# Scores, value and output products: the products of high parts issued ahead of those with a low part, each with its own wait

**Profiler page.** How to read it: one execution, slowest core, us unless ns; L and a number is a source line. 1 busy time by engine, 2 the same in 40 slices (tenths; PEclk the granted TensorE clock), 3 DMA queues, 4 the chain that set the end, 5 groups by cost and what they waited for, 6 DMA issues and landing times. The chain is left out here.

```text
span 1620.4 us, 27755 instructions
## 1 busy us (share of the span) xinstructions
PE 1517.6 (94%) x7754; PEld 1208.0 (75%) x7770; DVE 1225.8 (76%) x2052; ACT 1015.2 (63%) x2590; POOL 893.4 (55%) x698
## 2 busy tenths in 40 slices
PE   5899999999999999999999999999999999869997
PEld 4778787877777778878787877777778778655553
DVE  6777777787777778777777787777778777776886
ACT  4666667666666666666666666666666666554443
POOL 4555555465555555555555465555555555244775
PEclk9999999999999999999999999999999999989998
DMA  6001010111010010102010111010010101520322
GB/s 208 20 21 49 27 49 26 36 33 41 26 49 26 24 44 19 55 19 100 26 49 26 36 34 41 26 49 26 27 41 19 55 19 36 209 95 27 108 96 95
DMA packets 82292, 81.51 MB, mean 50 GB/s; under 512 B 5008, under 2 KB 58256, under 8 KB 82128
## 3 DMA queue, kind: packets, MB, share of 16 engines
q1 hardware_dynamic: 82256, 81.09, 15.4%
HBM read 70.58 MB, written 10.49 MB: 50 GB/s over the span
## 5 line engine op out<-in xcount | busy, mean ns | idle before, releaser
L1027 POOL TENSOR_TENSOR prob<-prob,rinv 128x512 f32<-128x512 f32 x128 | 133.8, 1045 | 324.5 <-DVE rinv L792 324.5
L440 PE MATMUL bank<-xn_hi,w_hi 128*128 (+1 forms) x768 | 306.0, 398 | 3.9 <-DVE rot_a L760 2.4
L440 PE MATMUL bank<-xn_lo,w_hi 128*128 (+1 forms) x768 | 301.1, 392 | 0.0
L440 PE MATMUL bank<-xn_hi,w_lo 128*128 (+1 forms) x768 | 300.9, 392 | 0.0
L1018 POOL TENSOR_TENSOR q_lo<-rot_a,q_hi 128x512 fp32r<-128x512 f32 x128 | 173.9, 1359 | 190.8 <-ACT q_hi L589 190.8
L1005 POOL TENSOR_TENSOR rot_b<-rot_b,cos_sin 128x512 f32<-128x512 f32 x160 | 214.2, 1339 | 5.8 <-ACT rot_b L575 5.8
L542 PE MATMUL bank<-wo_hi,o_hi 128*128 128x512 f32 x512 | 211.5, 413 | 1.4 <-DVE o_lo L886 1.4
L767 DVE TENSOR_TENSOR rot_a<-rot_a,rot_b 128x512 f32<-128x512 f32 x160 | 197.7, 1236 | 17.0 <-POOL rot_b L1005 16.0
L589 ACT ACTIVATE q_hi<-rot_a 128x512 fp32r<-128x512 f32 x128 | 80.5, 629 | 206.4 <-DVE rot_a L767 206.4
L668 ACT ACTIVATE pt_hi<-pt 128x512 fp32r<-128x512 f32 x128 | 81.0, 633 | 194.3 <-DVE pt L907 190.9
L542 PE MATMUL bank<-wo_hi,o_lo 128*128 128x512 f32 x512 | 201.4, 393 | 0.0
(11 more groups left out here) (124 smaller groups left out, 3415.5 us busy)
## 6 DMA issues: line engine op xcount, KB each, us to landing
raw<-in_L_attn_wq_dram SPq DMA_DIRECT2D x64, 256.0 KB, 2.7
raw<-in_L_attn_wo_dram SPq DMA_DIRECT2D x64, 256.0 KB, 3.1
raw<-in_L_attn_wk_dram SPq DMA_DIRECT2D x16, 256.0 KB, 2.6
raw<-in_L_attn_wv_dram SPq DMA_DIRECT2D x16, 256.0 KB, 2.5
xt<-in_L_attn_x_dram SPq DMA_DIRECT2D x16, 256.0 KB, 4.1
attention_scratch<-acc SPq DMA_DIRECT2D x16, 256.0 KB, 2.9
x_in<-in_L_attn_x_dram SPq DMA_DIRECT2D x16, 256.0 KB, 2.7
att_in<-attention_scratch SPq DMA_DIRECT2D x16, 256.0 KB, 3.0
```

Of the source, the lines that this page charges most:

```text
L440: last = pe.matmul(bank[:, :], w[:, c, k, :], rhs, start=(k == 0 and i == 0), stop=(k == KT - 1 and i == 2))
L1027: pool.tensor_tensor(cur, cur, over_keys(rinv[:, j % 2, :]), ALU.mult).then_inc(s_prob, 1)
```

**Starting point.**

| what | value |
|---|---|
| time, median of 3 runs | 1620.86 us (1619.33 to 1622.2) |
| span of the profiled execution | 1620.4 us |
| TensorE matmul busy (PE) | 1517.6 us, 94% |
| VectorE busy (DVE) | 1225.8 us, 76% |
| ScalarE busy (ACT) | 1015.2 us, 63% |
| GpSimd busy (POOL) | 893.4 us, 55% |
| mean granted clock of TensorE | 0.989 |

**Task.**

```python
xn = _layernorm(x)
q = _rope((xn @ wq).reshape(B, S, 32, 128))      # 32 query heads
k = _rope((xn @ wk).reshape(B, S, 8, 128))       # 8 key/value heads, 4 query heads on each
v = (xn @ wv).reshape(B, S, 8, 128)
scores = jnp.einsum('bqhgd,bshd->bhgqs', q.reshape(B, S, 8, 4, 128), k) * 128 ** -0.5
allowed = (j <= i) & (j > i - 128)               # a window of 128 tokens
attn = softmax(where(allowed, scores, min))
s = jnp.einsum('bhgqs,bshd->bqhgd', attn, v).reshape(B, S, 4096) @ wo
g = silu(ffn(xn))                                # int4 activations, ternary weights, int8 inner
out = x + s * g
```

**Change tried.** In each of the three products the matmuls with two high parts, and those of the high part with the low part of the keys, values or weights, are issued for all heads (or both key tiles) first, and wait for the high parts only. The matmuls with the low part of the queries, probabilities or attention outputs follow, behind a wait of their own. The number of matmuls and their operands stay the same. In the scores two heads share a bank, and only the first matmul of a bank starts it.

```diff
--- before.py
+++ after.py
@@ -456,19 +456,28 @@
 
             def scores(tile, block, j):
 
-                wait(pe, s_qklo, QK * (block + 1) - 1)
                 wait(pe, s_merged, tile)
                 j %= TPB
                 first = j == 0
                 keys = slice(j * P, (j + 1) * P) if first else slice((j - 1) * P, (j + 1) * P)
                 n = P if first else 2 * P
                 par, t = j // TPK % 2, j % TPK
+
+                def product(h, q, k, start, stop):
+                    dst = bank_s[h // 2][:, (h % 2) * 2 * P + 2 * P - n:(h % 2) * 2 * P + 2 * P]
+                    return pe.matmul(dst, q_tile(q, h, par, t), k[:, keys], start=start, stop=stop,
+                                     skip_group_check=True)
+
+                wait(pe, s_qklo, QK * block + 1)
                 for h in range(GROUP):
-                    if h == GROUP - 1:
-                        wait(pe, s_qklo, QK * (block + 1))
-                    dst = bank_s[h // 2][:, (h % 2) * 2 * P + 2 * P - n:(h % 2) * 2 * P + 2 * P]
-                    for i, (q, k) in enumerate(((q_hi, k_hi), (q_hi, k_lo), (q_lo, k_hi))):
-                        last = pe.matmul(dst, q_tile(q, h, par, t), k[:, keys], start=(i == 0), stop=(i == 2))
+                    if h in (0, GROUP - 1):
+                        wait(pe, s_qkhi, QK * block + (GROUP if h == 0 else GROUP + 1))
+                    product(h, q_hi, k_hi, h % 2 == 0, False)
+                    product(h, q_hi, k_lo, False, False)
+                for h in range(GROUP):
+                    if h in (0, GROUP - 1):
+                        wait(pe, s_qklo, QK * block + (GROUP if h == 0 else GROUP + 1))
+                    last = product(h, q_lo, k_hi, False, True)
                 last.then_inc(s_scores, 1)
 
             def transpose_p(tile, it, j):
@@ -507,15 +516,25 @@
                     pe.wait_ge(s_vlo, block + 1)
                     wait(pe, s_ohi, tile)
                     wait(pe, s_olo, tile)
-                    for before in range(min(j, 1) + 1):
+                    past = range(min(j, 1) + 1)
+
+                    def value_product(v, p, before, start, stop):
+                        return pe.matmul(bank_pv[:, :], v[:, j - before, :],
+                                         p[:, before, :, :].rearrange("p h n -> p (h n)"), start=start, stop=stop)
+
+                    for before in past:
+                        if before == 0:
+                            pe.wait_ge(s_pch, tile + 1)
+                        else:
+                            wait(pe, s_pph, (TPB - 1) * it + j)
+                        value_product(v_hi, pt_hi, before, before == 0, False)
+                        value_product(v_lo, pt_hi, before, False, False)
+                    for before in past:
                         if before == 0:
                             pe.wait_ge(s_pcl, tile + 1)
                         else:
                             wait(pe, s_ppl, (TPB - 1) * it + j)
-                        hi, lo = (a[:, before, :, :].rearrange("p h n -> p (h n)") for a in (pt_hi, pt_lo))
-                        for i, (a, b) in enumerate(((v_hi, hi), (v_lo, hi), (v_hi, lo))):
-                            last = pe.matmul(bank_pv[:, :], a[:, j - before, :], b, start=(before == 0 and i == 0),
-                                             stop=(before == min(j, 1) and i == 2))
+                        last = value_product(v_hi, pt_lo, before, False, before == past[-1])
                     last.then_inc(s_pv, 1)
                     if not (last_it and j >= TPB - 2):
                         scores(tile + 2, 2 * it + (j + 2) // TPK, j + 2)
@@ -530,7 +549,7 @@
                     if ahead(j + 1):
                         transpose_p(tile + 1, it, j + 1)
 
-                    pe.wait_ge(s_olo, tile + 1)
+                    pe.wait_ge(s_ohi, tile + 1)
                     wait(pe, s_acc, tile)
                     order = (0, 2, 1, 3)
                     for h in order:
@@ -538,9 +557,11 @@
                             pe.wait_ge(s_wlo, NCH + OWN * it + h + 1)
                         elif j == 0:
                             pe.wait_ge(s_wlo2, 2 * it + h - 1)
-                        for i, (o, w) in enumerate(((o_hi, wo_hi), (o_hi, wo_lo), (o_lo, wo_hi))):
-                            last = pe.matmul(bank_wo[:, :], o[:, h, :], w[:, h, :],
-                                             start=(h == order[0] and i == 0), stop=(h == order[-1] and i == 2))
+                        pe.matmul(bank_wo[:, :], o_hi[:, h, :], wo_hi[:, h, :], start=(h == order[0]), stop=False)
+                        pe.matmul(bank_wo[:, :], o_hi[:, h, :], wo_lo[:, h, :], start=False, stop=False)
+                    pe.wait_ge(s_olo, tile + 1)
+                    for h in order:
+                        last = pe.matmul(bank_wo[:, :], o_lo[:, h, :], wo_hi[:, h, :], start=False, stop=(h == order[-1]))
                     last.then_inc(s_wo, 1)
 
             for t in range(TPB):
```

**After the run.** Run time stayed within half a per cent, down by 0.24%.

| what | before | after |
|---|---|---|
| time, median of 12 runs | 1621.41 us (1619.33 to 1623.94) | 1618.58 us (1612.24 to 1619.5) |
| ratio to before, 95% interval | 1 | 0.9976 (0.9968 to 0.9985), that is about 3.9 us less; the two medians differ by 2.8 us |
| span of the profiled execution | 1620.4 us | 1617.3 us |
| median turn of 8 tiles in the trace | 86.83 us | 86.54 us |

What follows compares the result with a forecast made beforehand. TensorE, 94% busy, looked like the bound in attention, but the other engines' chain was taken to pace most of a turn. 3.5 us over 16 turns plus 1 us gave 1620.9 - 4.5, about 1616.4 us, range 1606 to 1620.5.

Steps and rivals of the forecast that it cites:

- the 50.8 us of TensorE's waits for low parts: TensorE's waits in attention that the change aims at, 32.1 + 18.7 us; most was forecast not to come back.
- the other engines' chain: Splits, rotations and exponentials, said to set the pace from a turn's second tile to its seventh, making TensorE's waits slack.
- the gain of a turn, 0.22 us: Path from the last query head's low part to the next turn, two matmuls shorter: 3.5 us over 16 turns.
- the start and the last turn: Stretches where less work is queued for TensorE; an estimated further gain of 1 us.
- The way to slower: About six additional waits in each of 128 tiles delay TensorE between short score matmuls: 6 us lost, about 1622.5 us.
- The rival of over 10 us: The chain leans on TensorE in each tile; much of 50.8 us returns, time nears 1580 us; chance 0.15.

**Why the prediction was right in its number and wrong in its reason.**

The prediction gave 1616.4 us, in a range of 1606 to 1620.5, and the changed kernel took 1618.58 us. The main cause of the gain is the output product, which the prediction did not name. In tile 6 of each turn of 8 tiles (numbered 0 to 7) it used to wait for the low part of the output, which VectorE had ready 0.05 us before its first matmul; waiting for the high part first lets it start about 0.21 us sooner. With the output product alone in the new order a turn took 86.62 us against 86.83, and the time was 0.9978 (0.9968 to 0.9989) of before, where the whole change gave 0.9976 (0.9968 to 0.9985).

Point by point:

- The prediction said that the 50.8 us of TensorE's waits for low parts would mostly not come back, since from the second to the seventh tile of a turn the other engines' chain sets the pace. That was right, but for the output product of tile 6, the seventh. With the value product alone in the new order, VectorE's 32 us of value waits vanished, TensorE's waits for the last query head's low part rose from 18.7 to 33.6 us, and a turn stayed at 86.82 us. With the scores alone in the new order the waits for that head's low part fell to 10.8 us, and a turn stayed at 86.83 us. With two more matmuls (0.46 us) in tile 5 of the changed kernel a turn stayed at 86.54 us; with the same two in tile 6 it took 86.99 us.
- It put the gain of a turn, 0.22 us, down to two score matmuls fewer behind the wait for the last query head's low part, the last wait on TensorE's path in a turn by its account. This step failed: "So the path from there through the last tile to the next turn is shorter by two matmuls". With the scores alone in the new order a turn took 86.83 us, the same as before, and the time was 1.0006 of before. The step took the path behind that wait to be free of other waits. It was not: the output product waited for the low part of the output, which is ready 2.4 us after the query head's low part, whatever the order of the scores. It was mis-sized as well: at the next projection the win was 0.08 us, not 0.22. About that much seems to come through once the output product no longer waits: a turn took 86.54 us with the whole change and 86.60 us with value and output products in the new order and the scores as before. That the two terms, 0.22 for the scores and 0.21 for the output product, are alike is chance, and so the nearness of the number is luck.
- For the start and the last turn it added 1 us. In the trace the last turn alone gave 2.2 us, and all of that is the value product's: with it alone the last stretch was 50.61 us long, with the output product alone 52.80, before 52.77. In the last turn there is less other work for TensorE to do, as no later block is projected: from 1340 to 1428 us its matmuls were busy for 77.3 us, against 84.9 us in a stretch as long from 700 us on. There the value waits lie on the path.
- It did not allow for stretches at half clock inside a turn, of which the profiled kernel before had none. In the profiled changed kernel TensorE ran at half clock after one wait of 0.57 us in front of the last score matmuls, and that turn was 1.6 us longer than the others. With the value product alone in the new order TensorE is idle there for longer in one piece, about 1.05 us against 0.58 us before, and three turns were longer, by 3.2 us together, which is more than its 2.2 us in the last turn, and the time was 1.0010 (1.0000 to 1.0020) of before.
- The way to slower, that the additional waits would hold up TensorE's stream by 0.05 us a tile, a price that no row showed, was not borne out: in the first 15 turns the intervals between tiles other than the one after tile 6 were as before within 0.05 us, with six more waits in each tile.
- The rival of over 10 us, by which the other engines depend on TensorE in each tile, was not borne out either: it needed the value waits on the path in every turn, and with the value product alone in the new order a turn was no shorter.

In sum 15 turns at about 0.28 us, 4.2 us, and the last turn's 2.2 us make 6.4 us, of which 3.9 us were measured by the ratio and 2.8 us between the medians. In size the granted clock accounts for the rest. Of the kernel before, in the runs taken beside the other kernels, 24 at a mean granted clock of 0.988 took 1623.7 us on average and 12 at 0.992 or 0.993 took 1619.3 us, about 1 us for 0.001 of the clock. The median of those runs was 0.989; the changed kernel had 0.986 or 0.987 in 11 of 12 runs, and took 1612.24 us in the one at 0.992. That the changed order causes this is shown only in part: the spans of the two profiled executions differ by 3.1 us, and of the 3.3 us missing there 1.6 are the longer turn and 1.6 the start, where the granted clock from 20 to 30 us was 0.66 against 1.00, before any of the changed products has begun. Where the clock fell in the other runs isn't shown.

**What to carry to other kernels.**

A wait counts where the engine that waits is the one others wait for next; find that stretch by adding a little work that nothing needs at one place and then at another, and see where the time moves. When two or three waits stand in a row on such a stretch, the last one sets the end, and it may show no idle time on the matmuls' own rows if the work ahead of it is still in the pipeline: read the weight loads' rows too, and compare the end of each operand with the start of its first user. Splitting one wait into an early part and a late one pays where the late part is the last to arrive, and nothing where a later wait takes it back.

**What the runs showed of the hardware.**

The matmuls' own rows hid the wait that mattered: in tile 6 before, the output product began 0.05 us after its operand was ready and 0.58 us after the four transposes ahead of it began, and the matmuls' timeline showed no idle time in front of it, since the busy time of the transposes (0.60 us) runs to their modelled end. The weight loads were idle there for 0.19 to 0.23 us in each of 15 turns, until VectorE's low part of the output was ready.

The granted clock fell to half after some of the waits for the last query head's low part. TensorE's timeline of the changed kernel, around the turn that was longer:

```profile
476.29 0.33 PE L468 MATMUL bank<-k_hi,q_lo 128*128 128x128 f32 x1 [0.57 <-POOL q_lo L1039]
...
477.52 0.63 PE L440 MATMUL bank<-xn_hi,w_hi 128*128 x1
477.94 0.63 PE L440 MATMUL bank<-xn_lo,w_hi 128*128 x1
```

Granted clock of the same kernel in stretches of 6 us (PEclk is the column behind the busy times):

```profile
470.00:476.00 6.00, 5.62 (x30) 4.44 (x28) 4.82 (x7) 3.56 (x11) 4.66 (x4) 1.00 0.00 0
476.00:482.00 6.00, 5.71 (x20) 4.57 (x21) 4.11 (x8) 3.64 (x11) 1.27 (x2) 0.72 0.44 134
482.00:488.00 6.00, 6.00 (x32) 5.06 (x31) 2.23 (x5) 3.15 (x12) 2.33 (x2) 1.00 0.29 106
```

For a few matmuls the start-to-start distance is 0.42 us instead of 0.23, at a granted level of 1.2 GHz instead of 2.4. It followed 1 of the 32 waits for that low part in the profiled changed kernel (mean 17.2 / 32 = 0.54 us), 3 of 32 with the value product alone and 4 of 32 with value and output alone (mean 1.05 us), and none in the kernel before (18.7 / 32 = 0.58 us), with the output product alone (0.59 us), with the scores alone (0.34 us) or with two more matmuls in tile 5 or 6 of the changed kernel (0.52 and 0.54 us). Each is one profiled execution. The mean granted clock of all runs points the same way, with 0.982 to 0.987 in the 24 runs of the two kernels with the long waits and 0.988 to 0.994 in the 24 with the scores alone or the output product alone. So longer single waits probably bring it on. They are not all of it: the changed kernel's waits are no longer than those before, and its clock was 0.986 or 0.987 in 11 of 12 runs. Why stays open. The Trainium skill, in "TensorE: Matmul & The Clock Gate", section "HAM oscillation — how this bites in real kernels", tells of a kernel whose TensorE drops to half clock at every one of its waits for DMA data, given there as about 3 to 5 us long. The traces agree in part only: the clock fell after waits here too, but after waits of 0.57 to 1.1 us, and after 7 of 64 of those of about 1 us.
